# A transformer block kernel with a self-attention, a cross-attention and a composed MLP: the difference product put ahead of each job, the first heads moved by two queues, and the first primitives loaded inside the last cross batch

### Which function is being tuned?

```python
# 1. differential self-attention with cosine logits, H = 8, DH = 16
q = (x @ Wq.T).reshape(b, n, H, 2, DH).transpose(0, 2, 3, 1, 4)      # k alike
v = (x @ Wv.T).reshape(b, n, H, 2 * DH).transpose(0, 2, 1, 3)
L1 = einsum('bhnd,bhmd->bhnm', _l2norm(q1), _l2norm(k1)) * cos_scale
L2 = einsum('bhnd,bhmd->bhnm', _l2norm(q2), _l2norm(k2)) * cos_scale
G = tanh(delta_gain.reshape(1, H, 1, 1) * (L1 - L2))
attn = softmax(L1 + G) - lambda_full * softmax(L2 - G)
y = einsum('bhnm,bhmd->bhnd', attn, v)
y = y * rsqrt(mean(y * y, -1) + RMS_EPS) * subln_weight * (1.0 - LAMBDA_INIT)
x = x + y @ Wo.T + bo
# 2. cross-attention to ctx_1024, 16 heads of 16, with an integer mask
scores = where(mask == 0, NEG_INF, einsum('bhqd,bhkd->bhqk', Q, K) / sqrt(16))
x = x + (softmax(scores) @ V) @ w_o.T
# 3. MLP; each weight is a softmax-weighted sum over the 32 best of 64 primitives
def _compose_weight(logits, A, B):
    vals, idx = top_k(logits, 32)
    return einsum('k,kir,kro->io', softmax(vals), A[idx], B[idx])
W1 = _compose_weight(fc1_logits, fc1_A, fc1_B)      # (256, 1024), rank 64 each
W2 = _compose_weight(fc2_logits, fc2_A, fc2_B)      # (1024, 256)
x = x + gelu(x @ W1) @ W2
```

### What was edited?

There are three parts. (1) In each unit of the self stage TensorE issues the difference product of the next unit ahead of the unit's job, no longer behind it; in units with kb = 2 the value products come behind both. (2) For the first four heads of the first batch, SyncE's queue writes and reads q and ScalarE's queue writes and reads k; before, SyncE's queue did all of it. (3) In the last cross batch the loads of the first four pairs of primitives are issued from an earlier point, between the transfers of the row shifts; VectorE weighs three of the pairs within the batch (at units 10, 11 and 12) and the fourth right behind it. TensorE then waits for all four pairs once and sets first products of the composition between each two of the five last jobs of the cross stage, where before it did the jobs with only the first two pairs among them.

```diff
--- before.py
+++ after.py
@@ -97,6 +97,7 @@
     ("q", 1, 0), ("k", 0, 1), ("mxT", -1, 0), ("xT", 0, 1), ("xT", 1, 1), ("q", 0, 1), ("count", 0, 0))
 
 AHEAD_SLOTS = {0: 0, 2: 1, 6: 2, 8: 3, 12: 4, 15: 5, 17: 6, 18: 7, 20: 8, 28: 9}
+WEIGHED = {10: 0, 11: 1, 12: 2}
 CROSS_BEHIND = (("group", 3), ("yT", 0), ("yT", 1), ("o", 0), ("o", 1))
 
 
@@ -333,6 +334,22 @@
                     engine.wait_ge(composed, jj * DEEP + (i + 1))
                     load_primitive(engine, jj * DEEP + i, i, two)
 
+        def first_heads(engine, kind):
+
+            h = slice(0, 4)
+            scr, j0 = (scr_q, 0) if kind == "q" else (scr_k, 1)
+            engine.wait_ge(parts_ready, 3)
+            for j, i in ((0, 0), (1, 1)) if kind == "q" else ((0, 0), (1, 1), (2, 0)):
+                engine.dma_start(scr[h, :, j].rearrange("h two d s -> (h two) d s"),
+                                 part16[:, i, 2 * j0, :]).then_inc(scr_written[0], 16)
+            engine.wait_ge(scr_written[0], 80)
+            for half in range(2):
+                for i in range(2):
+                    p0 = 64 * half + 32 * i
+                    rows = scr[h, half] if kind == "q" else scr[h, half, i:i + 2]
+                    engine.dma_start(heads[p0:p0 + 32, j0, h], rows.rearrange("h j d s -> (j d) h s")
+                                     ).then_inc(heads_ready[0], 16)
+
         @block.sync
         def _(sp):
             for dst, src in ((xs[:, 0], x[0]), (cst[:], consts), (ws[:], w_self), (sub[:], subln)):
@@ -383,11 +400,11 @@
 
             def spread_first_heads():
 
-                for c in range(KC):
-                    sp.wait_ge(parts_ready, 1 + 2 * c + 2)
-                    write_heads(c)
-                    sp.wait_ge(scr_written[c], 80)
-                    place_heads(0, c)
+                first_heads(sp, "q")
+                sp.wait_ge(parts_ready, 5)
+                write_heads(1)
+                sp.wait_ge(scr_written[1], 80)
+                place_heads(0, 1)
 
             def spread_heads(n, par):
 
@@ -452,6 +469,12 @@
                 sp.dma_start(scr_mx.rearrange("j h s -> (j h) s"), mxT[:]).then_inc(mx_written, 16)
                 sp.wait_ge(mx_written, written)
                 sp.dma_start(qx[XK:XK + 3, 4 * (k % 4):4 * (k % 4) + 4], scr_mx).then_inc(shift_ready, 16)
+
+            def load_pairs(i0, i1):
+
+                for i in range(i0, i1):
+                    for two in range(2):
+                        load_primitive(sp, i, i, two)
 
             def cross_transfers(b, jobs, one, two):
                 s = 4 * b
@@ -466,7 +489,16 @@
                     sp.wait_ge(x_ps, at(b, 32, FREE + 8))
                     sp.wait_ge(xscr_written[0], at(b, 144, 288))
                     read_heads(s + 4, 0)
+                if not one:
+                    sp.wait_ge(picked, 2)
+                    sp.wait_ge(mnext_ready, B)
+                    for c in range(KC):
+                        sp.wait_ge(xparts_ready[c], 2 * B)
+                        sp.wait_ge(xscr_written[c], 144 * B)
+                    load_pairs(0, 2)
                 shift_rows(b, 2, jobs.of["mxT", 1])
+                if not one:
+                    load_pairs(2, 3)
                 if one:
                     write_parts(b + 1, 1)
                     sp.wait_ge(x_ps, at(b, 32, FREE + 16))
@@ -481,14 +513,7 @@
                     read_heads(s + 6, 2)
                     shift_rows(b, 4, jobs.of["mxT", 3])
                 else:
-                    sp.wait_ge(picked, 2)
-                    sp.wait_ge(mnext_ready, B)
-                    for c in range(KC):
-                        sp.wait_ge(xparts_ready[c], 2 * B)
-                        sp.wait_ge(xscr_written[c], 144 * B)
-                    for i in range(DEEP):
-                        for two in range(2):
-                            load_primitive(sp, i, i, two)
+                    load_pairs(3, DEEP)
 
             def read_queries(g):
 
@@ -644,11 +669,6 @@
                         self_values(T, b, par, t - LAG)
                     elif t < LAG and before:
                         self_values(T - TILES, b - 1, 1 - par, TILES + t - LAG)
-                    if t in jobs.slot:
-                        job = jobs.slot[t]
-                        self_job(job, jobs, *job_sequence(job, b, par))
-                    if others and t in others:
-                        cross_job(*CROSS_AHEAD[others[t]], others[t])
                     if not before and t + 1 == TILES // 2:
                         pe.wait_ge(heads_ready[1], 128)
                     if t + 1 < TILES:
@@ -657,6 +677,11 @@
                         for c in range(KC):
                             pe.wait_ge(heads_ready[c], at(b, 128, 256))
                         difference(T + TILES, 1 - par, 0)
+                    if t in jobs.slot:
+                        job = jobs.slot[t]
+                        self_job(job, jobs, *job_sequence(job, b, par))
+                    if others and t in others:
+                        cross_job(*CROSS_AHEAD[others[t]], others[t])
 
                     if kb == LAG:
                         self_values(T, b, par, t - LAG)
@@ -890,9 +915,9 @@
                 cross_sequence(b, cross_middle(b), True)
             cross_sequence(B - 2, cross_sixth(), True)
             cross_sequence(B - 1, cross_last(), False)
-            def compose_first(i, first, final):
+            def compose_first(i, first, final, rows=range(KC)):
                 for n in range(2):
-                    for m in range(KC):
+                    for m in rows:
                         last = nc.tensor.matmul(bank[2 * m + n][:], pa1[i][:, m * P:(m + 1) * P],
                                                 pb1[i][:, n * 512:(n + 1) * 512], start=first, stop=final)
                 return last
@@ -914,19 +939,21 @@
                 cross_job(kind, i, B - 1, cross_last().used + n)
 
             pe.wait_ge(xexp_done, 2 * UNITS * B)
-            pe.wait_ge(weighted, 2)
+            pe.wait_ge(weighted, 2 * DEEP)
+            cross_behind(0)
             compose_first(0, True, False)
-            cross_behind(0)
-            pe.wait_ge(weighted, 4)
-            compose_first(1, False, False)
-            for n in range(1, len(CROSS_BEHIND)):
-                cross_behind(n)
+            cross_behind(1)
+            compose_first(1, False, False, range(1))
+            cross_behind(2)
+            compose_first(1, False, False, range(1, KC))
+            cross_behind(3)
+            compose_first(2, False, False)
+            cross_behind(4)
+            compose_first(3, False, False)
             pe.wait_ge(m_done, FREE + 64 * B)
             pe.wait_ge(xjob_read, cross_last().used + len(CROSS_BEHIND) + 1)
-            for i in range(2):
+            for i in range(DEEP):
                 compose_second(i, i == 0, False).then_inc(composed, 1)
-            for i in range(2, DEEP):
-                compose(i, i)
             with pe.Fori(1, NPAIR // DEEP - 1) as jj:
                 for i in range(DEEP):
                     compose(jj * DEEP + i, i)
@@ -1060,11 +1087,11 @@
                     square(job)
             for job in ahead.each({"v"}):
                 evacuate_job(job, 0)
-            for job in second.each({"xT", "q", "k"}):
-                if job[0] == "xT":
-                    evacuate_job(job, 1)
-                else:
-                    square(job)
+            for job in second.each({"xT"}):
+                evacuate_job(job, 1)
+            first_heads(act, "k")
+            for job in second.each({"q", "k"}):
+                square(job)
             act.wait_ge(s_par, 1)
             tanh(0, 0)
             self_sequence(0, 0, first, False, True)
@@ -1606,11 +1633,19 @@
                     xb = xs[:, bass.ds(n, 1), 2 * i:2 * i + 2].rearrange("p o t d -> p (o t d)")
                     vec.tensor_tensor(xb, XJOB, xb, ALU.add).then_inc(xjob_read, 1)
 
+            def weigh(j, i):
+                vec.tensor_scalar(pa1[i], pa1[i], pw[:, 0, bass.ds(j, 1)], None, ALU.mult).then_inc(weighted, 1)
+                vec.tensor_scalar(pb2[i], pb2[i], pw[:, 1, bass.ds(j, 1)], None, ALU.mult).then_inc(weighted, 1)
+
             def cross_sequence(b, jobs, one, two):
                 new_turn()
                 for t in range(UNITS):
                     g, kb = t // NB, t % NB
                     s, maxima = 4 * b + g, one or g < 2
+                    if not one and t in WEIGHED:
+                        i = WEIGHED[t]
+                        dve.wait_ge(pair_loaded[i], 128)
+                        weigh(i, i)
                     if maxima:
                         max_tile(s + 2, (g + 2) % 4, 4 * kb)
                         max_tile(s + 2, (g + 2) % 4, 4 * kb + 1)
@@ -1762,20 +1797,11 @@
                 cross_sequence(b, cross_middle(b), True, True)
             cross_sequence(B - 2, cross_sixth(), True, False)
             cross_sequence(B - 1, cross_last(), False, False)
-
```

(12 more changed lines are left out.)

### What did one profiled run look like?

One profiled execution on the slowest core, in us unless ns is written; L12 is line 12 of the kernel. 1 busy time (PEld: TensorE's weight loads), 2 busy tenths in 40 slices (PEclk: granted clock), 3 DMA queues, 4 the chain that ended last, 5 costly groups with the idle time before them and its releaser, 6 DMA issues.

```text
span 1667.8 us, 23533 instructions
## 1 busy us (share of the span) xinstructions
PE 1518.8 (91%) x6698; PEld 664.3 (40%) x6698; DVE 1032.3 (62%) x2007; ACT 883.1 (53%) x1157; POOL 481.0 (29%) x856
## 2 busy tenths in 40 slices
PE   3889999899999998869898999999998799999999
PEld 2323323233323332323242433334333366666666
DVE  5687887788888778677675776777675110121210
ACT  1477777677777877615555565565665300222221
POOL 5132433333342424254434362543611000000000
PEclk9899999999999999978999999999999999999999
DMA  4340303030303140333233333423330577000000
GB/s 160 88 108 22 92 31 83 31 83 30 82 30 83 34 107 23 87 99 109 66 110 90 102 93 105 114 78 107 85 84 8 128 202 176 0 25 13 25 13 26
DMA packets 99959, 126.45 MB, mean 76 GB/s; under 512 B 10262, under 2 KB 86486, under 8 KB 98582
## 3 DMA queue, kind: packets, MB, share of 16 engines
q1 hardware_dynamic: 96028, 117.50, 25.6%
q10 hardware_dynamic: 3840, 7.87, 1.9%
HBM read 90.41 MB, written 34.91 MB: 75 GB/s over the span
## 4 chain that ended last, share of the span: by engine, by line
PE 69%; DVE 15%; issue 8%; ACT 6%; DMA 1%; POOL 1%; SPq 1%; DVEq 0%; ACTq 0%; POOLq 0%
PE psum L628 9%; PE psum L771 7%; PE psum L958 7%; PE psum L949 7%; PE psum L745 6%; PE psum L757 4%; DVE SS L1455 4%; PE psum L735 4%; PE psum L896 3%; PE psum L722 3%; PE psum L903 3%; PE psum L599 3%; DVE mx L1585 3%; PE psum L641 3%; PE psum L618 3%
## 5 line engine op out<-in xcount | busy, mean ns | idle before, releaser
L1455 DVE SCALAR_TENSOR_TENSOR SS<-psum,cs,G 128x512 f32<-128x512 f32 x512 | 356.7, 743 | 133.6 <-ACT G L990 108.2
L1585 DVE TENSOR_REDUCE mx<-psum 128x1 f32<-128x512 f32 x480 | 313.1, 688 | 143.0 <-PE psum L745 139.3
L1080 ACT ACTIVATE PP<-psum 128x1024 f32<-128x1024 f32 x256 | 257.6, 1023 | 179.3 <-PE psum L757 168.5
L996 ACT ACTIVATE PP<-SS 128x1024 f32<-128x1024 f32 x256 | 269.2, 1052 | 61.7 <-DVE SS L1455 61.4
L628 PE MATMUL psum<-PP,v 128*64 128x512 f32 x1024 | 281.4, 628 | 13.3 <-ACT PP L996 13.3
L990 ACT ACTIVATE G<-psum,cs 128x512 f32<-128x512 f32 x256 | 175.4, 685 | 103.8 <-PE psum L618 100.9
L745 PE MATMUL psum<-heads 96*128 96x512 bf16 x480 | 173.6, 392 | 15.2 <-DVE mx L1585 11.5
L757 PE MATMUL psum<-heads 99*128 99x512 bf16 x508 | 156.5, 391 | 17.9 <-issue 17.7
L771 PE MATMUL psum<-PP,vx 128*32 128x512 f32 x1024 | 140.7, 622 | 4.7 <-ACT PP L1080 4.7
L1155 ACT ACTIVATE heads<-psum 128x512 f32<-128x512 f32 x64 | 38.2, 597 | 160.5 <-PE psum L949 160.5
L1526 DVE TENSOR_TENSOR xs<-psum,xs 128x512 f32 (+1 forms) x16 | 11.1, 692 | 180.0 <-PE psum L958 180.0
(11 more groups left out here) (208 smaller groups left out, 1973.8 us busy)
## 6 DMA issues: line engine op xcount, KB each, us to landing
scr_xk<-part SPq DMA_DIRECT2D x96, 128.0 KB
heads<-scr_xk SPq DMA_DIRECT2D x32, 384.0 KB, 4.2
heads<-scr_q SPq DMA_DIRECT2D x64, 128.0 KB, 4.2
heads<-scr_k SPq DMA_DIRECT2D x64, 128.0 KB, 4.5
v<-in_mask SPq DMA_DIRECT2D x8, 1024.0 KB, 5.0
sq<-scr_n SPq DMA_DIRECT2D x28, 256.0 KB
scr_k<-part SPq DMA_DIRECT2D x48, 128.0 KB
scr_xq<-part SPq DMA_DIRECT2D x48, 128.0 KB
```

The source lines that it names most:

```text
L996: nc.scalar.activation(PP[:, kb // 2, 2 * (kb % 2):2 * (kb % 2) + 2], SS[:, kb % 2], ACT.Exp).then_inc(exp_done, 1)
L1080: nc.scalar.activation(PP[:, kb % 2, 2 * p:2 * p + 2], psum[:, 2 * p:2 * p + 2], ACT.Exp, scale=float(XD) ** -0.5).then_inc(xexp_done, 1)
L1455: vec.scalar_tensor_tensor(SS[:, kb % 2, half], PAIR[kb % 2][half][:], cs[:, half, h:h + 1], G[:, kb % 2], ALU.mult, (ALU.add, ALU.subtrac ...
L1585: vec.tensor_reduce(mx[:, i % NB, 4 * g + i // NB:4 * g + i // NB + 1], MAXB[i % 2], AX.X, ALU.max, negate=True).then_inc(m_done, 1)
```

### What were the times without the change?

| | |
|---|---|
| time, median of 3 runs | 1667.46 us (1667.34 to 1674.51) |
| the profiled execution | 1669.61 us, span 1667.8 us |
| busy: TensorE / weight loads | 1518.8 us (91%) / 664.3 us (40%) |
| busy: VectorE, ScalarE, GpSimd | 1032.3 (62%), 883.1 (53%), 481.0 us (29%) |
| mean granted TensorE clock | 0.964 of full speed |
| chain that ended last | TensorE 69%, VectorE 15%, issue 8%, ScalarE 6%, DMA 1% |

### What did the forecast say?

The prediction took TensorE to bound the kernel, at 91% of the span. Its terms of 5 us (self stage), 4 us (start) and 3 us (behind the cross stage) summed to 12 us, so 1655 us, range 1643 to 1665 us.

### Did it help?

Change in run time: -0.76%.

The changed kernel took 1656.74 us (median of 4, 1653.9 to 1658.69) against 1667.6 us for the kernel before: a ratio of 0.9924 with a 95% interval of 0.9894 to 0.9953. The medians are 10.9 us apart and the ratio stands for 12.7 us; both are inside the range of the prediction.

What follows compares the result with a forecast made beforehand.

Steps and rivals of the forecast that it cites:

- The self stage: Self stage: shorter exp and sum waits, less new tanh waits, were to give net 0.6 us per batch, 5 us in all.
- 4.4 us per batch: Self stage, 182 to 830 us: TensorE's waits of 11.9 us for tanh, 11.0 for exp and 5.5 for the sum.
- new waits mainly in the unit of the second value job: Self stage, kb = 2: difference product waits for tanh behind a head's evacuation, up to 1.8 us, new mainly once per batch.
- no work leaves TensorE: Whole kernel: the change removes no work from TensorE, 91% of the span, so the gain can only be its waits.
- The start: First difference product, at 62.46 us: two queues land the heads near 58.6 us, so about 4 us go.
- The prediction's other condition: Start: the first difference product also needs the picked primitives, which were there at 58.5 us.
- Behind the cross stage: Behind the last cross batch: composition products fill four waits of 0.69, 0.78, 0.88 and 0.69 us, 3 us.
- a row shift that comes late: Last cross batch: the earlier loads may hold up one row shift and cost back under 1 us.

### Why the total was right and two of its three reasons were not

**The main cause.** The gain comes from the order of TensorE's own instructions in the self stage. With the difference product ahead of each job and nothing else changed, the kernel was 8 us faster (ratio 0.995, interval 0.9932 to 0.9968), about 6 us of it at an equal granted clock (an estimate from the clocks and times of 59 executions, interval 4.7 to 7.5). In four kernels with the new order TensorE was busy in that stage for 587.0 to 588.6 us, in three with the old one for 599.7 to 601.9 us: 13 us less for the same matmuls. It was idle for 48.6 to 52.4 us instead of 43.9 to 45.6, so 5 us were lost to waits. The net of 8 us is the self stage falling from 645.2 us (mean of three) to 637.4 us (mean of four).

**What is the clock's.** In the four traces with the new order the granted clock was at its lower level (1.2 GHz) for 23.9 to 27.3 us of that stage, in the three with the old one for 29.3 to 34.1 us. With busy time at the lower level counted as half, an estimate, the two groups are 576.0 to 576.4 us and 585.8 to 586.6 us: 10 of the 13 us are the order, 3 are the clock. Whether the order moves the clock is not shown: with the new order kept out of the units with kb = 2 the stage had 36.1 us at the lower level, more than any other.

**Where the 10 us lie.** In rows without a wait, a unit with half of a projection took 0.09 us less in the new order, one with four transposes 0.04 to 0.05 us less, the head transposes with kb = 2 0.17 us less. Summed over 235 of 255 units, without idle time and without those that the lower clock touches, the new order took 10.4 us less, 6.7 us of it in units with kb other than 2. With the new order kept out of the units with kb = 2 it was 7.6 us in 233 units. Two kernels with the old order differ from before by 0.5 and 0.2 us in the same count. The weight loads show what is likely behind it. Of the unit with half of the output projection, the rows of the weight loads before, and then after:

```profile
348.65 1.59 PEld L611 LDWEIGHTS psum<-ws,yT 128*128 128x128 f32 x8 [0.81 <-issue]
350.26 0.10 PEld L618 LDWEIGHTS psum<-heads 128*128 128x128 f16 x1
350.79 0.10 PEld L641 LDWEIGHTS psum<-heads 64*128 64x128 f16 x2 [0.42 <-issue]
```

```profile
345.40 0.10 PEld L643 LDWEIGHTS psum<-heads 128*128 128x128 f16 x1 [0.81 <-ACT G L1017]
345.41 1.71 PEld L636 LDWEIGHTS psum<-ws,yT 128*128 128x128 f32 x8
347.45 0.10 PEld L666 LDWEIGHTS psum<-heads 64*128 64x128 f16 x2 [0.33 <-issue]
```

Before, the float32 load of the job began at 348.65 us, only when the value products were through; such a load takes 0.19 us, a float16 one 0.10 us. After, the load that stands open behind the value products is the float16 one, and the job's float32 load begins at 345.41 us, during the difference product, 0.22 us before the job's first product. A dear open load became a cheap one, about 0.1 us per job. That the loads are the reason is read from these rows and was not isolated by a run; that the order is the reason is shown. The Trainium skill, on the page "TensorE: Matmul & The Clock Gate", section "Weight-path perf modes — Fast Weight Load (FWL) and DoubleRow", says that full loads of 128 columns go faster for types other than float32; the trace agrees, 190 ns for a float32 load (L958) and 100 ns for a bfloat16 one of 128 columns (L757) in the page of before.

**The self stage: size near, reason wrong.** The prediction read the waits in a stretch that begins in the second batch and ends 122 us behind the self stage, and made 4.4 us per batch of it; over the whole stage it is 39.5 / 8 = 4.9 us, a small difference. It took 5 us from waits: those for exp and for the sum were to shrink, and new waits for tanh were to cost less. The first half came true: in the whole self stage the wait for exp fell from 13.3 to 6.5 us and that for the sum from 9.3 to 4.2 us. The second failed: that for tanh rose from 16.9 to 34.9 us, in 47 waits instead of 16, so the three grew from 39.5 to 45.6 us. The step that failed was to count new waits mainly in the unit of the second value job. There they are 0.8 to 0.9 us per batch, 6.8 us of the 18 us that are new. The others stand in more units with kb = 2: 0.4 to 0.5 us in most batches in each of two units with transposes, and in the unit of the first value job 1.8 us in one batch and 0.2 to 0.6 us in six. There ScalarE evacuates a head before that tanh, and the job no longer stands between. The larger fault is one step earlier: the prediction held that no work leaves TensorE and so looked for nothing but waits, and the busy time was not fixed. Its term of 5 us came close by luck, as the waits cost 5 us more and the busy time gave 13 us. Keeping the old order in units with kb = 2 brought the waits back to 37.0 us, kept about three quarters of the shorter busy time, and ended at 1659.87 us against 1662.62 us for the new order everywhere. At an equal clock that is 3.9 us better (2.2 to 5.6, an estimate as above), so in those units the new order costs more than it gives.

**The start: wrong.** The prediction had 4 us from two queues, with the heads landed near 58.6 us, an estimate without its working. The first difference product came at 62.94 us, and two queues alone gave a ratio of 0.9994. Earlier issues did not become earlier landings. With one queue the last of the eight reads was issued at 59.5 us and the product came 2.9 us later; with two it was issued at 56.4 us and the product came 6.5 us later. The step that failed was to let earlier issues of the heads bring an earlier landing; such a read of 128 KB took 2.9 to 3.0 us from issue to landing with one queue (median, 54 to 64 us) and 4.1 to 5.0 us with two queues alone. From the first issue of a read to the product it was 7.8 to 8.4 us with one queue and 7.8 to 8.4 us with two. The DMA engines were full for most of that, shown by the busy time of each stretch in the changed kernel (the last two numbers are the DMA share, which counts a packet where it starts and can pass 1, and GB/s):

```profile
56.00:58.00 2.00, 2.00 (x4) 0.84 (x3) 0.19 (x1) 1.15 (x2) 0.00 (x0) 0.68 1.01 235
58.00:60.00 2.00, 1.49 (x4) 0.38 (x2) 0.97 (x2) 0.63 (x1) 0.00 (x0) 1.00 1.14 211
```

Before, with one queue, the share was 0.85 from 58 to 60 us and 0.86 from 60 to 62 us. Holding the writes of the second four heads back until the reads had landed left the lag at 6.2 us, so it is not those writes either; from 58 to 60 us, just ahead of the product, the share there was 0.21, and why the last landing still took that long is open. The prediction's other condition moved as well: the picked primitives, done at 58.54 us before, were done at 60.77 us in the changed kernel (60.59 + 0.18), so heads at 58.6 us would not have let the product start then. The Trainium skill, on the page "DMA: Bandwidth & Descriptors", section "Issuing engines are not separate DMA queues", says that DMAs started by different engines run on the same 16 DMA engines, and that several issuers save only the time of issuing; these traces agree, with the ratio of 0.9994 for two issuers.

**Behind the cross stage: right in its stretch, about 2 us in the time.** The prediction had 3 us from filling four waits, less up to 1 us for a row shift that comes late. From the last score product of the cross loop to the first of the MLP it was 128.2 to 130.4 us in five kernels with the old order (mean 129.4) and 124.2 to 125.3 us in three with the new one (mean 124.8): 4.6 us. The late row shift cost 1.1 to 1.4 us in the last batch, where the prediction had under 1 us. That leaves over 3 us, but the kernel with this part alone measured a ratio of 0.9998 (0.9986 to 1.001), so at most 2.3 us, and the whole without it was 2.0 us slower than with it (and with the writes of the second four heads held back), with overlapping intervals. A lower granted clock hid part of it: at an equal clock this part alone is 2.2 us faster (1.0 to 3.4), an estimate as above. Where the rest of the 3 us goes stays open.

**The sum.** 5 + 4 + 3 = 12 us was forecast. The stretches of all the kernels give 8 + 0 + 3, about 11 us, and the medians 10.9 us. The total was near because a term that was too large (the start) met one that was too small and had another reason (the self stage). At an equal clock the three parts alone give 6 + 0 + 2 = 8 us, so some of the nearness is the clock.

### What carries over to other kernels?

On a path that an in-order engine sets, the busy time is not a constant: when instructions change places, compare the step from start to start over rows without a wait, and look which weight load stands open behind which product. Read waits and busy time as two separate terms of a stage; here one grew by 5 us and the other fell by 13. Compare the granted clock to three digits before a difference of a few us is read as the kernel's: here 0.001 of it went with 0.9 us, and it both made part 1 look larger and hid part 3. Before a transfer is split over two queues, look at the share of the DMA engines while it runs: where they were full here, earlier issues only lengthened the time to landing.

### What did the runs show of the hardware?

- The cost of a product depends on its neighbour. In the rows shown, a float32 weight load of 128 columns took 0.19 us and began only behind value products, which fill half of the array's columns, but during the difference product, which fills all of them; the difference product took 0.22 us ahead of a job and 0.31 to 0.32 us ahead of score products.
- Eight reads of 128 KB on two queues took as long as on one, 7.8 to 8.4 us from the first issue to the first use, at 211 to 252 GB/s in the stretches with two queues in which the DMA engines' share was 1.0 or more.
- The order of a few instructions per unit moved the busy time of TensorE by 10 us in 600 with busy time at the lower clock counted as half.
- Executions of one kernel on one chip had a mean granted clock of 0.959 to 0.969; 0.001 of it went with 0.9 us in 1670.
